# Attention with a mixture of experts on one core: where ScalarE treats the pieces of the experts' weights

### What does this kernel compute?

```python
x = x + tanh(g_xattn) * xattn(layernorm(x), ctx)     # window of 16, 16 heads of 16
x = x + tanh(g_ffn) * ffn(layernorm(x))              # below
# xattn
Q = query @ Wq.T + bq;  K = kv @ Wk.T + bk;  V = kv @ Wv.T + bv
scores = einsum('bhsd,bhswd->bhsw', Q, Kw) / sqrt(16)  # Kw, Vw: the last 16 keys
out = einsum('bhsw,bhswd->bhsd', softmax(scores), Vw) @ Wo.T + bo
# ffn: E = 8, TOP_K = 2, capacity
top_logits, top_idx = top_k(xf @ w_g.T, 2)
h = square(relu(einsum('ecd,edf->ecf', buf, c_fc)))
expert_out = einsum('ecf,efd->ecd', h, c_proj)
out = sum(expert_out[top_idx, rank] * softmax(top_logits), axis=1)
```

### What does the change do?

ScalarE's `high_piece` for piece r-1 stands in step r, behind the copies of `pT`, `oT` and `x2T` and ahead of `norm2`; before, that of piece r ended step r. GpSimd's `low_piece` and the queue's store follow one step later as well, and the queue's load in step r is that of piece r instead of r+1. The norms of x for the next group (`norm_out`), before two in the middle and two near the end of a step, all stand at the end of it. The amount of work is the same.

```diff
@@ SyncE's queue
-                if valid(k, r, 1):
-                    b = (r - 1) % 2
-                    sp.wait_ge(wp_done, cnt(k, r - 1))
-                    sp.dma_start(piece_of(k, r - 1)[1], wp_s[:, b]).then_inc(wp_out[b], 16)
-                    if valid(k, r, -1):
-                        sp.dma_start(wp_raw[:, b], piece_of(k, r + 1)[0]).then_inc(wp_in[b], 16)
+                if valid(k, r, 2):
+                    b = r % 2
+                    sp.wait_ge(wp_done, cnt(k, r - 2))
+                    sp.dma_start(piece_of(k, r - 2)[1], wp_s[:, b]).then_inc(wp_out[b], 16)
+                    if valid(k, r, 0):
+                        sp.dma_start(wp_raw[:, b], piece_of(k, r)[0]).then_inc(wp_in[b], 16)
@@ GpSimd
-                if valid(k, r, 0):
-                    low_piece(k, r)
+                if valid(k, r, 1):
+                    low_piece(k, r - 1)
@@ ScalarE
-                for base in at(r, -1):
-                    norm_out(k, base, (0, 1))
+                if valid(k, r, 1):
+                    high_piece(k, r - 1)
                 if not at(r, 3):
                     for base in at(r, 0):
                         prep(k, base, 0)
...
                 for base in at(r, -1):
-                    norm_out(k, base, (2, 3))
-                if valid(k, r, 0):
-                    high_piece(k, r)
+                    norm_out(k, base, range(GB))
```

### What did one profiled run look like?

One profiled execution on the slowest core, in us unless ns is written; L12 is line 12 of the kernel. 1 busy time (PEld: TensorE's weight loads), 2 busy tenths in 40 slices (PEclk: granted clock), 3 DMA queues, 4 the chain that ended last, 5 costly groups with the idle time before them and its releaser, 6 DMA issues.

```text
span 1485.3 us, 43970 instructions
## 1 busy us (share of the span) xinstructions
PE 1338.4 (90%) x15551; PEld 1103.8 (74%) x15551; DVE 1037.3 (70%) x2252; ACT 927.6 (62%) x1686; POOL 729.2 (49%) x744
## 2 busy tenths in 40 slices
PE   4788988888888899739699999999999999999996
PEld 2566767676677677622488888888888888888885
DVE  5678888888888888979565666665665656666663
ACT  3477777777777776629455565555565555655553
POOL 5455445555545554300165555555555555555553
PEclk9799999999999999955699999999999999999998
DMA  5345555555555555475145544444445544444443
GB/s 171 95 118 132 136 133 144 140 143 134 138 138 141 139 137 129 123 241 247 41 81 76 80 80 78 80 76 77 77 82 76 81 75 81 78 78 78 79 78 40
DMA packets 311458, 161.59 MB, mean 109 GB/s; under 512 B 229504, under 2 KB 290080, under 8 KB 310240
## 3 DMA queue, kind: packets, MB, share of 16 engines
q1 hardware_dynamic: 284000, 120.47, 31.7%
q0 software_dynamic: 27264, 38.41, 16.8%
HBM read 72.28 MB, written 53.23 MB: 85 GB/s over the span
## 4 chain that ended last, share of the span: by engine, by line
PE 49%; DMA 1%; issue 0%; DVE 0%; SPq 0%; ACT 0%; POOL 0%; POOLq 0%
PE pe_h L1365 25%; PE pe_y L1379 25%; DMA xe_T<-xe_hl 1%; SPq L1263 0%; DMA rows_in<-xn_rows,idx_st 0%; DVE xe_hl L1421 0%; POOL out_rows L1293 0%; DVE sq_sb L1427 0%; ACT r_sb L1337 0%; DVE h_hl L1430 0%; ACT xe_hl L1316 0%; ACT y_sb L1327 0%; POOL rows_in L1283 0%; DVE idx_st L1409 0%; SPq L1259 0%
## 5 line engine op out<-in xcount | busy, mean ns | idle before, releaser
L1365 PE MATMUL pe_h<-xe_T,we_sb 128*128 128x256 f16 x3408 | 420.0, 273 | 13.9 <-DMA xe_T<-xe_hl 13.8
L1379 PE MATMUL pe_y<-we_sb,h_hl 128*128 x3408 | 418.1, 273 | 0.0
L1427 DVE TENSOR_TENSOR sq_sb<-r_sb 128x512 f32<-128x512 f32 x284 | 196.0, 690 | 271.2 <-ACT r_sb L1337 271.2
L1365 PEld LDWEIGHTS pe_h<-xe_T,we_sb 128*128 x3408 | 334.0, 98 | 54.8 <-issue 15.3
L1379 PEld LDWEIGHTS pe_y<-we_sb,h_hl 128*128 128x128 f16 x3408 | 333.5, 98 | 38.6
L1283 POOL DMA_INDIRECT rows_in<-xn_rows,idx_st x142 | 160.2, 1128 | 369.9 <-DVE idx_st L1409 338.7
L1337 ACT ACTIVATE r_sb<-pe_h 128x512 f32<-128x512 f32 x284 | 167.9, 591 | 186.6 <-PE pe_h L1365 186.5
L1293 POOL DMA_INDIRECT out_rows<-y_sb,idx_st x142 | 249.6, 1758 | 56.9 <-issue 42.4
L1430 DVE TENSOR_TENSOR h_hl<-sq_sb,h_hl 128x512 f16<-128x512 f32 x284 | 196.6, 692 | 11.5 <-DVE sq_sb L1427 0.6
L1341 ACT ACTIVATE h_hl<-r_sb 128x512 f16<-128x512 f32 x284 | 179.0, 630 | 9.1
L403 POOL TENSOR_TENSOR wp_s<-wp_raw,wp_s 128x512 f16<-128x512 f32 x64 | 74.0, 1156 | 148.2 <-ACT wp_s L523 148.2
(11 more groups left out here) (160 smaller groups left out, 1927.7 us busy)
## 6 DMA issues: line engine op xcount, KB each, us to landing
wp_raw<-in_w SPq DMA_DIRECT2D x64, 256.0 KB, 4.9
w_split<-wp_s SPq DMA_DIRECT2D x64, 256.0 KB, 4.7
we_sb<-w_split SPq DMA_DIRECT2D x8, 2048.0 KB, 14.7
xg<-in_x SPq DMA_DIRECT2D x16, 512.0 KB, 4.7
cg<-in_ctxT SPq DMA_DIRECT2D x16, 512.0 KB, 5.4
qd<-q_hl SPq DMA_DIRECT2D x128, 64.0 KB, 3.6
out_rows<-x SPq DMA_DIRECT2D x64, 128.0 KB, 4.3
xn_rows<-xn SPq DMA_DIRECT2D x64, 128.0 KB, 3.3
```

The costliest lines, as they stand in the source:

```text
L1365: i = pe.matmul(ps_h[:, c % 2, half * MT:(half + 1) * MT], weights(v, w, ci * F + f * P, P), xT[:, b, a, ci], start=(ci == 0 and w == 0 an ...
L1379: i = pe.matmul(ps_y[:, b, s, 0:D], h_hl[:, c % HR, a, half * MT + s * P:half * MT + (s + 1) * P], weights(v, w, at, D), start=(c == 0 and ...
L1427: dve.tensor_tensor(sq_sb[:, c % 2], r_sb[:, c % 2], r_sb[:, c % 2], ALU.mult).then_inc(sq_done, 1)
```

### How long did it take before?

| | before |
|---|---|
| median of 3 (lowest to highest) | 1483.26 us (1480.74 to 1483.93) |
| profiled execution, time / span | 1487.37 / 1485.3 us |
| mean granted clock | 0.938 |
| PE busy | 1338.4 us, 90% |
| DVE busy | 1037.3 us, 70% |
| ACT busy | 927.6 us, 62% |
| POOL busy | 729.2 us, 49% |

### Did it help?

The edit cost 6.8% of the run time.

| | before | after |
|---|---|---|
| median of the runs compared (lowest to highest) | 1483.6 us (1480.74 to 1488.87) | 1584.47 us (1581.4 to 1588.45) |
| ratio to before, 95% interval | | 1.0677, [1.0639, 1.0715] |
| profiled execution, time / span | 1487.37 / 1485.3 us | 1581.4 / 1579.6 us |
| mean granted clock, whole span | 0.938 | 0.911 |
| first load of experts' weights (`we_sb`), the end of the attention stage | 639.7 us | 734.7 us |

The kernel became 6.8% slower, about 101 us. The last row places it: the attention stage ends 95.0 us later, and the spans of the two profiled executions differ by 94.3 us. Nothing was lost behind it.

The account below looks back on a forecast made before the run. The prediction took a ring through the second norm, the queue and the piece's load to bound the attention stage: groups of about 42 us against 36.2, over 13 groups 57 to 80 us more, so 1550 us, range 1515 to 1580.

Parts of the forecast that it names:

- Direction and ring: Attention stage: norm, store, load, landing and copies bound norm to norm, 7.9 us plain, 16.9 with heads; slower at chance 0.93.
- the length of a group of four steps: Attention stage: at least 40.6 us, about 42 with the shift of V and load of x, against 36.2 before.
- no less: Plain step of the attention stage: 1.63 us to load issue, 5.0 landing, about 1.25 copies, so 7.9 norm to norm.
- 13 groups: Attention stage: the groups spaced four steps apart, over which the added time was put at 57 to 80 us.
- The 36.2 us: Group length before the change: four steps of 9.04 us, from a piece's ScalarE copies over 62 intervals, 66.9 to 627.6 us.
- They add no bound of their own: Norms of x, moved to the end of the step: claimed to add no bound; no size given.
- The other side: Attention stage: loads arrive in time, about 25 of roughly 55 us of VectorE's waits return, 1458 us; chance of faster 0.04.

### Why was the prediction wrong in size, and what it had right?

**The main cause.** The time lies in a ring of waits that the change closed. SyncE's queue issues the load of piece r behind the store of the second norm's rows of sequence r-2. ScalarE now wants that piece one step later, ahead of its next second norm, and that norm is what releases the queue again. In one step of four, eight transfers that spread the heads of q hold the queue for about 7.5 us ahead of the load. ScalarE's waits for raw pieces rose from 21.3 to 185.9 us in the attention stage. With only the place of the piece's store and load in the queue changed, ahead of the heads' and the other transfers of the step, the changed kernel took 1486.2 us instead of 1584.47, level with the kernel before (ratio 0.9977). With three buffers for the raw pieces (and the load one step earlier) and three for the split ones it took 1450.63 us, 0.9745 of the kernel before, with all engines' work and ScalarE's new order unchanged.

**Direction and ring: right.** The prediction said that the load cannot be there in time, worst in the step whose queue first spreads the heads of q, which it put at 16.9 us from second norm to second norm. The changed kernel shows 16.45 us there (437.64 to 454.09), 7.45 us of it ScalarE idle for the landing. The Perfetto Trace Analysis page of the Trainium skill, section Optimization Strategy, says that the same gap repeating on an engine can mean too few buffers. The traces agree: from 60 to 740 us a gap of 5.8 to 9.5 us came in each of the 14 steps that spread the heads, and with a third buffer of each kind it was gone. Here an earlier place in the queue removed nearly all of it too (6.3 us left of 110.4), with two buffers of each kind.

**The size: wrong, 1550 us with a range to 1580, measured 1584.47.** The step that failed is the length of a group of four steps under the ring. The prediction put it at about 42 us, 5.8 over a mean of 36.2 before; between the fourth and the last spreading of the heads it was 43.52 against 36.96, 6.56 over. The prediction added four steps as if the ring were the only bound in each: 16.9 us for the heads' step, 7.9 for a plain one, twice, and about 9.3 for the one with the shift of V. In the group from 437.64 to 481.39 they took 16.45 (heads), 10.11 (the step after), 9.64 (shift of V) and 7.55 (plain). The miss is the second, 10.1 for 7.9. There the piece has landed, and ScalarE runs from 454.09 to 464.20 without a gap: exponentials, V, the full copy, four norms of x, turned weights, heads, the piece and the first copies of the next group. The plain step was not held by the ring in most groups either: it took 7.27 us (430.37 to 437.64, with 0.53 us of waiting for GpSimd's shift), less than the 7.9 called "no less", as loads landed in 4.3 us at the median and not in 5.0.

The kernel before already held the 10 us. These are the second norms of that step and all waits between them:

```profile
394.21 0.60 ACT L513 ACTIVATE xn<-x,shift,rstd 128x256 f32<-128x256 f32 x1 [0.20 <-POOL shift L432]
395.05 0.84 ACT L505 ACTIVATE es<-es 128x768 f32<-128x768 f32 x1 [0.24 <-DVE es L876]
...
400.56 0.63 ACT L519 ACTIVATE wp_raw<-wp_raw 128x512 f32<-128x512 f32 x1 [1.86 <-DMA wp_raw<-in_w]
...
406.79 0.60 ACT L513 ACTIVATE xn<-x,shift,rstd 128x256 f32<-128x256 f32 x1 [1.02 <-POOL shift L432]
```

The distance is 12.58 us, less 3.12 us of waits, and two more norms of x, moved here by the change, add about 1.0 us: 10.4 us of ScalarE's own work, an estimate from these rows. A step is the largest of its bounds, so this one had to be compared with the ring's 7.9.

**The counting: also short.** The prediction's 13 groups are those from the fourth spreading of the heads on. They lost 88 us: 12 x 6.56 = 79 up to the last spreading, and 9.5 behind it (81.5 against 72.0 us to the experts' first load). Another 6.7 us was lost before them (130.93 against 124.25), which the prediction left out. Together that is the 95 us of the profiled executions; the medians differ by 6 more. Against this, 13 groups at the prediction's own 42 us would have given 75 us, and 1550 stands for 67. The 36.2 us, moreover, was a mean over the whole stage, ends included. Read in the same way, from the scaling copies of all pieces, the changed kernel has

```profile
L519 ACT ACTIVATE wp_raw<-wp_raw x63: 621/629/635, 68.7 to 726.6; 128x512 f32<-128x512 f32 x63
```

62 intervals of 10.61 us, so 42.4 us a group, 6.3 over 36.2. Such a mean belongs to all 62 intervals, 15.5 groups: 97 us, where 13 groups give 82.

**A strand it did not see.** The prediction's ring ran through the piece's load alone. The store of piece r-2, issued just ahead of the load, frees the split buffer that the rounding copy needs one step later, and makes the same ring. It cost nothing extra in the changed kernel, hidden behind the load's longer strand: three split buffers alone left the time where it was (1593.73 us, ratio 1.0713). But it held the kernel when the load was freed: a third raw buffer alone gave 1546.26 us, with 149.6 us of ScalarE waiting for stores.

**The norms of x.** "They add no bound of their own" was right within a few microseconds: the kernel before with the four norms at the end took ratio 1.0023, and the changed kernel with them put back 1.0692 against 1.0677.

**The other side.** The prediction held that the pieces' copies taken from ahead of the turned weights could give back about 25 us if only the transfers came in time. With three buffers of each kind the kernel was about 38 us faster than the one before (0.0255 x 1489.24), with VectorE's wait for the turned weights at 21.0 us instead of 53.4. The change has a good half; two buffers of each kind and this order of the queue did not allow for it. The old order on ScalarE with three buffers was not run, so how the 38 us divide between order and buffers is not shown.

**The clock.** The changed kernel's granted TensorE clock was lower from 100 to 600 us, 0.87 against 0.94. In the group from 437.64 to 481.39 ScalarE waited for TensorE once, 2.15 us in the heads' step, and then still waited 7.45 us for the piece; the next step has no wait at all. So in this group the lower clock did not set the length. What it costs over the whole stage stays open, as the runs change clock and waits together.

### What carries over to other kernels?

When work moves one step later, follow each buffer around. What must happen before its next transfer is issued, in which queue and behind what, and in which step is the result wanted? If that path comes back to its start in one step, add it up, for the load and for the store that frees the other buffer. Then compare each step with the engine's own work, for the larger of the two is the step, and multiply a mean only by the groups over which it was taken. In this kernel a third buffer of each kind opened the ring, and an earlier place in the queue shortened it. Opening the longer of two parallel strands gained only the difference to the other, and opening the shorter one nothing.

### What did the runs show of the hardware?

The granted TensorE clock followed the waits. Each row gives a kernel's busy time of PE, PEld, DVE, ACT and POOL from 100 to 600 us, then the clock; first the changed kernel, then the one before, then that with three buffers of both kinds.

```profile
100.00:600.00 500.00, 397.96 (x6011) 303.85 (x6004) 347.30 (x751) 303.06 (x541) 216.71 (x315) 0.87 0.46 119
```

```profile
100.00:600.00 500.00, 443.53 (x7229) 350.25 (x7226) 414.45 (x893) 363.31 (x643) 257.84 (x375) 0.94 0.53 139
```

```profile
100.00:600.00 500.00, 447.38 (x7689) 351.87 (x7687) 441.82 (x961) 382.38 (x689) 268.13 (x404) 1.00 0.56 148
```

In the same 500 us TensorE executed 6011, 7229 and 7689 matmuls, and was granted 0.87, 0.94 and 1.00 of full speed (2.4 GHz). Over the whole span the same matmuls (about 15,550 in each trace) were busy 1369.3 us in the changed kernel, 1338.4 before and 1316.5 with the ring open: where TensorE waited more, it also spent more busy time on the same work. The TensorE: Matmul & The Clock Gate page of the Trainium skill, Part 1, says that the throttled state is the default and activity releases it; the three rows agree in direction, as the clock rises with the number of matmuls.

The heads' eight transfers, 64 KB each, held the issuing queue about 7.5 us (836 ns each at the median in the changed kernel), while one landed 3.6 us after its issue at the median. With the piece's load issued just ahead of them, it landed in 4.5 us at the median, against 4.3 behind them: their cost to the load was in the queue, not in the transfers.
